# Top six marked by replacement, one operation each for probabilities and keys, and a Newton step that ends in PSUM

**Trace summary.** How to read it: one execution, slowest core, us unless ns; L and a number is a source line. 1 busy time by engine, 2 the same in 40 slices (tenths; PEclk the granted TensorE clock), 3 DMA queues, 4 the chain that set the end, 5 groups by cost and what they waited for, 6 DMA issues and landing times.

```text
span 1270.4 us, 15843 instructions
## 1 busy us (share of the span) xinstructions
PE 1137.4 (90%) x5237; PEld 726.5 (57%) x5237; DVE 720.0 (57%) x1036; ACT 493.7 (39%) x870; POOL 432.0 (34%) x309
## 2 busy tenths in 40 slices
PE   2789788989999989889888299999999999999997
PEld 1334344434444444434343288878887888888886
DVE  7899998946546556444554343354434644464442
ACT  4464662123343333333333343363335333443331
POOL 6868772037667666556666100000000000000000
PEclk9889888989999999999998599999999999999999
DMA  4953312049999999999999733225322442224220
GB/s 139 342 214 113 142 65 71 37 150 354 360 354 357 366 365 361 358 354 355 353 362 351 243 135 100 99 75 210 121 99 75 150 182 100 100 75 144 91 72 34
DMA packets 67690, 254.98 MB, mean 201 GB/s; under 512 B 8080, under 2 KB 16528, under 8 KB 58832
## 3 DMA queue, kind: packets, MB, share of 16 engines
q1 hardware_dynamic: 55856, 236.36, 51.6%
q0 software_dynamic: 11776, 17.83, 6.3%
HBM read 230.57 MB, written 28.05 MB: 204 GB/s over the span
## 4 chain that ended last, share of the span: by engine, by line
PE 40%; DMA 10%; ACT 2%; issue 2%; POOL 2%; DVE 1%; SPq 0%; DVEq 0%; POOLq 0%; ACTq 0%
PE bank L1570 28%; PE bank L1583 12%; DMA side_sb<-in_side_u 7%; DMA acc_odd<-y_e,sidx_now 2%; DMA acc_even<-y_e,sidx_now 1%; ACT L789 1%; ACT gu_raw L795 1%; POOL wkv_tmp L407 1%; DMA wkv_tmp<-acc_odd 1%; ACT gu_raw L789 0%; ACT wkv_tmp L703 0%; POOL acc_even L488 0%; POOL acc_odd L488 0%; DVE wkv_tmp L956 0%; DVE gu_raw L1293 0%
## 5 line engine op out<-in xcount | busy, mean ns | idle before, releaser
L1570 PE MATMUL bank<-x1f_hi,dn_hi 128*128 128x512 f32 x512 | 200.7, 392 | 5.8 <-DVE x1f_lo L1285 3.2
L1465 PE MATMUL bank<-gu_raw,xs 128*64 128x352 f32 x1024 | 173.5, 483 | 29.5 <-DMA gu_raw<-in_moe_gu 28.7
L1570 PE MATMUL bank<-x1f_hi,dn_lo 128*128 128x512 f32 x512 | 199.7, 390 | 0.0
L1570 PE MATMUL bank<-x1f_lo,dn_hi 128*128 128x512 f32 x512 | 199.7, 390 | 0.0
L1259 DVE TENSOR_TENSOR gu_raw<-gu_raw,bank 128x512 f32<-128x512 f32 x64 | 44.0, 688 | 208.7 <-ACT gu_raw L812 208.7
L1465 PEld LDWEIGHTS bank<-gu_raw,xs 128*64 128x64 f32 x1024 | 71.1, 141 | 133.5 <-issue 86.0
L812 ACT ACTIVATE gu_raw<-bank 128x512 f32<-128x512 f32 x64 | 38.3, 598 | 259.2 <-PE bank L1570 259.2
L1570 PEld LDWEIGHTS bank<-x1f_hi,dn_hi 128*128 128x128 f32 x512 | 96.5, 188 | 28.7 <-ACT gu_raw L795 5.1
L1570 PEld LDWEIGHTS bank<-x1f_lo,dn_hi 128*128 128x128 f32 x512 | 96.5, 189 | 19.9
L1570 PEld LDWEIGHTS bank<-x1f_hi,dn_lo 128*128 128x128 f32 x512 | 96.4, 188 | 20.0
L1489 PE MATMUL bank<-dn_raw,hs 128*64 128x256 f32 (+1 forms) x768 | 99.6, 395 | 2.6 <-ACT hs L722 1.3
(11 more groups left out here) (165 smaller groups left out, 1946.1 us busy)
## 6 DMA issues: line engine op xcount, KB each, us to landing
gu_raw<-in_moe_gu SPq DMA_DIRECT2D x64, 1408.0 KB, 23.3
dn_raw<-in_ffn_w SPq DMA_DIRECT2D x64, 768.0 KB, 4.4
dn_raw<-in_moe_down SPq DMA_DIRECT2D x64, 512.0 KB, 21.4
dn_raw<-in_moe_tail SPq DMA_DIRECT2D x64, 192.0 KB, 23.4
side_sb<-in_side_u SPq DMA_DIRECT2D x27, 256.0 KB, 10.5
x_rows<-xrow SPq DMA_DIRECT2D x4, 1152.0 KB, 4.8
x_sb<-in_x_u SPq DMA_DIRECT2D x8, 512.0 KB, 3.8
acc_even<-y_sh SPq DMA_DIRECT2D x16, 256.0 KB, 6.4
```

The costliest lines, as they stand in the source:

```text
L1465: mm = pe.matmul(moe_bank[s][side * CAP:(side + 1) * CAP, 0:I], xs[:, s4, j, :], gu_raw[:, at:at + I], start=j == 0, stop=j == NJ - 1)
L1570: mm = pe.matmul(dst[:, :], w[:, s, at:at + P], x[c % 2][:, j * T:(j + 1) * T], start=j == 0 and n == 0, stop=j == NJ - 1 and n == 2)
```

**Starting point.**

| | before |
|---|---|
| time, median of 3 (lowest to highest) | 1274.14 us (1273.16 to 1274.66) |
| profiled execution: own time, span | 1272.3 us, 1270.4 us |
| TensorE matmul busy | 1137.4 us (90%) |
| VectorE busy | 720.0 us (57%) |
| ScalarE busy | 493.7 us (39%) |
| GpSimd busy | 432.0 us (34%) |
| mean granted TensorE clock | 0.957 of full speed |

**Task.**

```python
out = sigmoid(r) * (num / maximum(den, 1e-8)) * (0.8 + 0.2 * tf)      # x0, the rows that are routed
logits = x0 @ gate_w.T
scores = softmax(logits)
topk_w, topk_i = top_k(scores, 6)
...
# per expert: the first 64 tokens, in order, that chose it; y = (silu(x @ w_gate) * (x @ w_up)) @ w_down
```

**Patch.**

1. ScalarE's exponential of the logits is written in place in PSUM (`logit_bank`), and `pexp` is gone; the probabilities of all four token tiles come from one VectorE operation of 256 columns that multiplies the bank by the reciprocals, broadcast, where there were four of 64 columns. TensorE, which reuses the bank, waits for `p_ready` where it waited for `pexp_ready`.
2. The search for the indices of the top 8, their cast, and the compare against all expert numbers and its reduction (two halves of 768 columns each) are gone. Ranks seven and eight of the top 8 are overwritten with -1, `match_replace` writes -1 over the six chosen probabilities of each tile, and one operation of 256 columns turns "below zero" into the key, where four multiplied.
3. The second Newton operation writes to `seed`, a PSUM bank, in place, and the ratio reads its factor there; it was `den_inv` in SBUF.

```diff
@@ -122,16 +122,12 @@
             passing = [sb(f"passing{n}", [P, T], stack=early) for n in range(5)]
             x_sb = sb("x_sb", [P, 2, 2, T], stack=early)
             nmax, psums = sb("nmax", [P, TT], stack=early), sb("psums", [P, TT], stack=early)
-            prec, pexp = sb("prec", [P, TT], stack=early), sb("pexp", [P, TT, E], stack=early)
-            mkey = pexp
-            top8, top8_i = sb("top8", [P, TT, 8], stack=early), sb("top8_i", [P, TT, 8], U32, early)
-            top8_f = sb("top8_f", [P, TT, 8], stack=early)
-            onehot = sb("onehot", [P, TT // 2, TOPK, E], stack=early)
+            prec, mkey = sb("prec", [P, TT], stack=early), sb("mkey", [P, TT, E], stack=early)
+            top8 = sb("top8", [P, TT, 8], stack=early)
 
             keys = sb("keys", [P, 2 * CAP + T], stack=early)
             slot_key = sb("slot_key", [P, 2 * CAP], stack=early)
-            tok_f, tok_h = onehot[:, 0, 0, :], onehot[:, 0, 1, :]
-            empty_f = sb("empty_f", [P, E], stack=early)
+            tok_f, tok_h, empty_f = (sb(n, [P, E], stack=early) for n in ("tok_f", "tok_h", "empty_f"))
 
             ek_odd = sb("ek_odd", [P, T], stack=early)
             side_third = sb("side_third", [P, T], stack=early)
@@ -159,7 +155,7 @@
         S = {name: ctx.enter_context(nc.semaphore(name)) for name in ("cond_in wu_in const_in sdn_in csum_done tf_ready exp_w_done dec0_ready fac_ready "
                      "k_ready e_ready ekv_ready dv_ready den_scanned scans_done den_added den_ready num_added numer_ready edges_zero wkv_ready wkv_chain logits_done "
                      "key_capped bonus_capped bonus_ready den_floored log_done seed_ready num_summed gate_ready "
-                     "turn_done turn_copied xrow_sent nmax_done nmax_ready pexp_ready p_ready route_chain "
+                     "turn_done turn_copied xrow_sent nmax_done nmax_ready pexp_ready p_ready prec_ready top6_ready chosen "
                      "mask_ready sh_gu_done sh_silu_ready sh_h_ready sh_y_ready sh_d_done acc_init zero_sent "
                      "best_ready slots_ready slots_t_done idx_chain idx_ready "
                      "turn_begun gather_begun scatter_begun bank_pad xt_done xs_ready "
@@ -563,8 +559,8 @@
                 if b:
                     act.wait_ge(S["p_ready"], b)
                 for tt in range(TT):
-                    ins = act.activation(pexp[:, tt, :], logit_bank[:, tt * E:(tt + 1) * E], ACT.Exp,
-                                         bias=nmax[:, tt:tt + 1], accum_out=psums[:, tt:tt + 1])
+                    at = logit_bank[:, tt * E:(tt + 1) * E]
+                    ins = act.activation(at, at, ACT.Exp, bias=nmax[:, tt:tt + 1], accum_out=psums[:, tt:tt + 1])
                 ins.then_inc(S["pexp_ready"], 1)
 
             def copy_row(b, tt):
@@ -937,14 +933,14 @@
                 vec.wait_ge(S["seed_ready"], unit + 1)
                 V.tensor_tensor(den_inv, den_inv, seed[:, :], ALU.mult).then_inc(S["wkv_chain"], 1)
                 vec.wait_ge(S["wkv_chain"], 2 * unit + 1)
-                V.scalar_tensor_tensor(out=den_inv, in0=den_inv, scalar=2.0, in1=seed[:, :],
+                V.scalar_tensor_tensor(out=seed[:, :], in0=den_inv, scalar=2.0, in1=seed[:, :],
                                        op0=ALU.subtract, op1=ALU.mult).then_inc(S["wkv_chain"], 1)
                 if unit >= len(x_ring):
                     vec.wait_ge(S["sh_gu_done"], ((unit - len(x_ring)) // NJ + 1) * SM)
                 vec.wait_ge(S["numer_ready"], unit + 1)
                 vec.wait_ge(S["wkv_chain"], 2 * unit + 2)
                 V.scalar_tensor_tensor(out=x0_of(b, unit % NJ)[:, :], in0=num[:, :], scalar=neg_scale[:, unit:unit + 1],
-                                       in1=den_inv, op0=ALU.mult, op1=ALU.mult).then_inc(S["wkv_ready"], 1)
+                                       in1=seed[:, :], op0=ALU.mult, op1=ALU.mult).then_inc(S["wkv_ready"], 1)
 
             def wkv_clamp(unit, v, arrived, use):
 
@@ -984,47 +980,34 @@
                 vec.wait_ge(S["nmax_done"], b + 1)
                 V.tensor_scalar(nmax[:, :], nmax[:, :], -1.0, None, ALU.mult).then_inc(S["nmax_ready"], 1)
 
-            chain, OPS = S["route_chain"], 7
-
             def probabilities(b):
 
                 vec.wait_ge(S["pexp_ready"], b + 1)
-                V.reciprocal(prec[:, :], psums[:, :]).then_inc(chain, 1)
+                V.reciprocal(prec[:, :], psums[:, :]).then_inc(S["prec_ready"], 1)
                 if b:
                     vec.wait_ge(S["xrow_sent"], b * DMA)
-                vec.wait_ge(chain, b * OPS + 1)
-                for tt in range(TT):
-                    ins = V.tensor_scalar(xrow[:, tt, C:XR], pexp[:, tt, :], prec[:, tt:tt + 1], None, ALU.mult)
-                ins.then_inc(S["p_ready"], 1)
+                vec.wait_ge(S["prec_ready"], b + 1)
+                V.tensor_tensor(xrow[:, :, C:XR], logit_bank[:, 0:TT * E].rearrange("p (t e) -> p t e", e=E),
+                                prec[:, :].rearrange("p (t o) -> p t o", o=1).to_broadcast([P, TT, E]), ALU.mult).then_inc(S["p_ready"], 1)
                 vec.wait_ge(S["p_ready"], b + 1)
                 for tt in range(TT):
                     ins = V.max(top8[:, tt, :], xrow[:, tt, C:XR])
                 ins.then_inc(S["top8_ready"], 1)
+
+            def token_keys(b):
+
                 vec.wait_ge(S["top8_ready"], b + 1)
-                for tt in range(TT):
-                    ins = V.max_index(top8_i[:, tt, :], top8[:, tt, :], xrow[:, tt, C:XR])
-                ins.then_inc(chain, 1)
-                vec.wait_ge(chain, b * OPS + 2)
-                V.tensor_copy(top8_f[:, :, :], top8_i[:, :, :]).then_inc(chain, 1)
-
-            def token_keys(b):
-
+                V.memset(top8[:, :, TOPK:8], -1.0).then_inc(S["top6_ready"], 1)
                 if b:
                     vec.wait_ge(S["turn_done"], turns(MASK, b - 1))
-                for half in range(2):
-                    at = slice(half * TT // 2, (half + 1) * TT // 2)
-                    vec.wait_ge(chain, b * OPS + 3 + 2 * half)
-                    V.tensor_tensor(onehot[:, :, :, :],
-                                    iota_e[:, :].rearrange("p (a b e) -> p a b e", a=1, b=1).to_broadcast([P, TT // 2, TOPK, E]),
-                                    top8_f[:, at, 0:TOPK].rearrange("p t (k o) -> p t k o", o=1).to_broadcast([P, TT // 2, TOPK, E]),
-                                    ALU.is_equal).then_inc(chain, 1)
-                    vec.wait_ge(chain, b * OPS + 4 + 2 * half)
-                    V.tensor_reduce(mkey[:, at, :], onehot[:, :, :, :].rearrange("p t k e -> p t e k"), AX_X,
-                                    ALU.add).then_inc(chain, 1)
-                vec.wait_ge(chain, b * OPS + 7)
+                vec.wait_ge(S["top6_ready"], b + 1)
                 for tt in range(TT):
-                    ins = V.tensor_scalar(mkey[:, tt, :], mkey[:, tt, :], key_col[:, b * TT + tt:b * TT + tt + 1], None, ALU.mult)
-                ins.then_inc(S["mask_ready"], 1)
+                    ins = V.match_replace(mkey[:, tt, :], top8[:, tt, :], xrow[:, tt, C:XR], -1.0)
+                ins.then_inc(S["chosen"], 1)
+                vec.wait_ge(S["chosen"], b + 1)
+                V.scalar_tensor_tensor(out=mkey[:, :, :], in0=mkey[:, :, :], scalar=0.0,
+                                       in1=key_col[:, b * TT:(b + 1) * TT].rearrange("p (t o) -> p t o", o=1).to_broadcast([P, TT, E]),
+                                       op0=ALU.is_lt, op1=ALU.mult).then_inc(S["mask_ready"], 1)
 
             def shared_h(b, m):
                 rows = P if m < SM - 1 else SLAST
@@ -1375,7 +1358,7 @@
 
                 pe.wait_ge(S["wkv_ready"], b * NJ + js[-1] + 1)
                 if b:
-                    pe.wait_ge(S["pexp_ready"], b)
+                    pe.wait_ge(S["p_ready"], b)
                 for j in js:
                     for tt in range(TT):
                         mm = pe.matmul(logit_bank[:, tt * E:(tt + 1) * E], x0_of(b, j)[:, tt * P:(tt + 1) * P],
@@ -1454,7 +1437,7 @@
                 pe.wait_ge(gu_in[s4], (e.fours + 1) * DMA)
                 pe.wait_ge(S["xs_ready"], e.pair + 1)
                 if isinstance(e.i, int) and e.off < 2:
-                    pe.wait_ge(S["pexp_ready"], B)
+                    pe.wait_ge(S["p_ready"], B)
                     if e.off:
                         pe.wait_ge(S["sh_h_ready"], 3 * SM - 1)
                 else:
```

**Forecast.** VectorE was taken to set the pace of scan and routing, with TensorE the next bound. VectorE sheds 32 us net plus 6 from the ratio, about 38; three quarters, 29 us, arrive: 1274 - 29 = 1245 us, range 1234 to 1256.

**After the run.** New time over old: 0.9712, so faster.

The kernel takes 1237.37 us (median of 4 runs, 1234.97 to 1239.72) against 1274.16 us: 36.8 us less, ratio 0.9712 with a 95% interval of 0.9688 to 0.9737. In a second comparison on one chip it took 1237.59 us against 1272.18, ratio 0.9731 (0.9694 to 0.9768). The profiled execution took 1234.97 us with a span of 1233.1 us.

The account below looks back on a forecast made before the run.

Parts of the forecast that it names:

- What VectorE sheds: Scan and routing stage: routing operations give 32 us net and the ratio 6 us more, about 38 us off VectorE.
- The index search, the cast and the old key multiplications: VectorE's routing work: these removed operations were estimated at 7 us, beside 33.7 us of other removed operations.
- The memset and four replacements: New marking of the chosen experts on VectorE: about 1.3 us per sequence, memset included.
- The multiplication of 256 columns from PSUM: New probability operation on VectorE: about 0.4 us per sequence, by the compare's time per column.
- The new key operation: New 256-column operation on VectorE: about 0.4 us per sequence, by the compare's time per column.
- The ratio of the scan: VectorE in the scan: 1483 ns in eight units falls to about 0.75 us, giving 6 us more.
- Contention with GpSimd: Ratio on VectorE: with one operand in PSUM, no waiting for GpSimd at the SBUF port, about 0.75 us.
- The four probability operations: VectorE's routing: four multiplications per sequence counted as lost work, 12.0 us in all.
- How much arrives at the end: Whole kernel: three quarters of VectorE's 38 us, 29 us, reach the end because TensorE is the next bound.
- TensorE's room: TensorE in scan and routing: 8.75 us idle in 33, waits of 6.1 and 5.9 us; then VectorE and ScalarE wait.
- granted clock: TensorE's second stretch: its clock of 0.84 should rise as gaps close; no size in us given.
- The strongest way to the other side: Scan and routing: new operations read slower than estimated, TensorE runs more at lower clock; near 1279 us; chance of slower 0.02.

**Why the prediction was right, and which term was mis-sized.**

**Main cause.** The kernel got faster by 36.8 us (1274.16 to 1237.37) because VectorE, the engine that sets the pace of the scan and routing stage, had 36.9 us less to do before the experts' slots were known (the slots say which token takes which place in each expert). It had been busy for 233.4 of the 257.7 us until then, and is busy for 196.5 of 224.2 in the changed kernel; so 33.5 us of the saving arrived at the slots. The expert stage behind it starts that much earlier. Putting unused VectorE work of 21.9 us back behind the operation that gives the mask (the marks of each token's chosen experts) moved the slots 19.3 us later and the time to 1261.46 us, though TensorE's wait for the mask stayed away; so the main part is the length of VectorE's queue, not how early the mask comes.

**What VectorE sheds: 38 us predicted, 36.9 measured, with errors in single terms that nearly cancel.** The compares, reductions, index search and key multiplications gave most of it: with the marking by replacement alone the slots came 23.6 us earlier and the kernel took 1250.37 against 1272.29 us. The index search, the cast and the old key multiplications, estimated at 7 us, took 7.2. The memset and four replacements of a sequence were put at 1.3 us and took 1.1 (119.54 to 120.62 us of the order of time below, one value-load and one replacement per tile). The multiplication of 256 columns from PSUM was put at 0.4 us and took 0.425. The new key operation, put at 0.4 as well, took 0.84 on average, between 0.43 and 1.44, which makes 1.8 us over four sequences. The ratio of the scan (numerator times reciprocal, once per unit) was to give 6 us, counted for the eight slowest alone; all sixteen fell from 18.9 to 12.0 us, by 6.9. Against that, a negation of 128x4 that the change does not touch rose by 1.6 us (1.1 to 2.7). The removed operations had taken 33.7 + 7.2 = 40.9 us and the new ones take 9.4, so the terms come to 40.9 - 9.4 + 6.9 - 1.6 = 36.8 us. VectorE in order of time, the changed kernel:

```profile
119.54 0.07 DVE L1000 MEMSET top<- 128x8 f32 x1
119.72 0.09 DVE L1005 MATCH_VALUE_LOAD mkey<-top,xrow 128x8 f32 x1
119.80 0.21 DVE L1005 MATCH_REPLACE8 mkey<-top,xrow 128x64 f32<-128x64 f32 x1
...
120.62 1.44 DVE L1008 SCALAR_TENSOR_TENSOR mkey<-mkey,key_col 128x256 f32<-128x256 f32 x1
```

The key operation has both tensor inputs in SBUF, which is the pattern of the next point.

**Contention with GpSimd: right.** The prediction expected the ratio to fall to 0.75 us once its factor is read from PSUM, and it did: 748 ns for all sixteen, where eight had averaged 1483 and eight 874. With that part alone the kernel took 1266.12 against 1272.29 us and the slots came 4.4 us earlier. GpSimd was held up as well: the same 117 operations until the slots took it 149.0 us before and 142.6 with that part alone. The four probability operations were the same case, which the prediction booked as removed work without saying so: with only their input moved to PSUM, still sixteen of them, they took 277 ns instead of 810, 3.4 us instead of 12.0. The kernel before shows why, in order of time, first VectorE and then GpSimd:

```profile
119.92 3.89 DVE L997 TENSOR_SCALAR xrow<-pexp,prec 128x64 f32<-128x64 f32 x4
```

```profile
119.99 1.31 POOL L449 TENSOR_TENSOR wkv_tmp<-wkv_tmp 128x512 f32<-128x512 f32 x1
121.27 1.25 POOL L426 TENSOR_TENSOR wkv_tmp<-wkv_tmp,side_sb 128x512 f32<-128x512 f32 x1
122.49 1.27 POOL L455 TENSOR_TENSOR wkv_tmp<-wkv_tmp,x_sb 128x512 f32<-128x512 f32 x1
```

Four operations of 64 columns last as long as three of GpSimd's that stand back to back beside them, and end with the third (123.81 and 123.76 us); in the last sequence, with GpSimd idle, four took 0.74 us.
**How much arrives at the end: the term that was mis-sized.** The prediction let three quarters of VectorE's saving through, since TensorE, busy for all of 95 to 127 us, was to become the bound and make VectorE wait for logits and ScalarE for banks. 33.5 of 36.9 us arrived, 91%: 3.4 us were lost where the prediction set 9 aside. That is 4.5 of the 7.6 us by which 1245 us was too high, inside the range; the rest is the open part below. Two things had been sized wrongly. First, VectorE's idle time until the slots grew only from 24.3 to 27.7 us: its wait for the logits was 2.7 us after and 3.1 before, the one for the shared expert's activations 6.5 after and 4.1 before. ScalarE did wait more for TensorE's banks, but by little: 27.5 us against 26.0 for the shared expert's gates, and 14.8 against 11.1 for its outputs. Second, TensorE's room was larger than its idle time. It ended its wait for the mask (6.1 us) and most of that for the slots (5.9 to 1.9), and with the gaps closed its granted clock rose, from 0.91 to 0.95 up to the last logits and from 0.84 to 1.00 from there to the slots. About 550 matmuls took 182.3 us in place of 196.2: 13.9 us of TensorE time that the prediction named as a direction and did not put into the sum. No run separates what this was worth from the shorter queue of VectorE. The last logits alone, same 32 matmuls, took 3.68 us where they had taken 7.09 after idle gaps of 3.0 and 2.2 us. They took 7.09 again with the ratio's part alone, after gaps of 2.9 and 2.2 us, and 3.68 with the marking alone, after a single gap of 0.8. The granted clock over these logits was 0.50 before and 1.00 after, the engine's two levels of 1.2 and 2.4 GHz.

That TensorE is still not the sole bound is shown by putting the Newton step and the ratio's factor back into SBUF in the otherwise changed kernel: the slots came 4.1 us later, nearly what the same part gained alone (4.4 us), and the kernel took 1246.52 against 1237.59 us. But VectorE was busy for 7.8 us more there, and only 4.1 of them arrived. The same part alone brought 4.4 of 5.4 us, and moving only the probabilities' input to PSUM 5.2 of 7.0. So for these small parts the predicted three quarters was near; what lifted the whole to 91% was the marking, which brought 23.6 us at the slots for 22.6 of VectorE's time. It also ended TensorE's wait for the mask, but that this is why so much arrived is not shown.

**Part left open.** The slots account for 33.5 us, the medians differ by 36.8 in one comparison and 34.6 in another. The expert stage, which streams weights, took 448 to 457 us in eight traces without following the kernels' work, so the rest is not assigned. The strongest way to the other side, new operations slower than estimated and TensorE longer at the lower clock, did not come: of the new operations only the one for the keys was clearly slower than estimated, by about 1.8 us in all, and the clock went the other way.

**What to carry to other kernels.**

Find the engine whose queue is full in the stage of the change and count what leaves that queue, wherever in it: here 91% of it arrived, between 53% and 104% for single parts, and 21.9 us of work that stood behind the handoff in the same queue still cost 19.3. While GpSimd streams SBUF, give each small VectorE operation one input from PSUM, or none that needs the shared pair; that was worth 8.6 us in sixteen multiplications of 64 columns, of which VectorE's total kept 7.0. A second engine near its bound can have more room than its idle time if it runs part of the stage at the lower clock: TensorE's 196.2 us until the slots were no floor, since practically the same matmuls later took 182.3.

**What the runs showed of the hardware that was not expected.**

- Contention moves when it is taken away. With the ratio's factor in PSUM, a negation of 128x4 rose from 285 to 673 ns on average (up to 1012); with the probabilities in PSUM, the compares went from 1241 to 1357 ns and the cast from 181 to 351. So even an operation of four columns can be drawn out: in the changed kernel one took 0.91 us beside a GpSimd operation of 1.26, while the shortest took 0.17. Of the 8.6 us that the moved input saved in its own operations in the second case, VectorE's total up to the slots kept 7.0.
- Overwriting by value is cheap for short rows: a value load and replacement over 64 columns took 0.87 us for the four tiles of a sequence (119.72 to 120.59 us in the changed kernel), 0.22 each, where the compares and reductions over six ranks took 1.36 us per tile (9.9 and 11.8 us over 16 tiles).
